# A three-block decoder layer on one core: the value bias moved from every tile's residual into the context's values, with new orders on all five engines

## The diff under test

1. `xat_residual` and its buffer `y1b` are gone. In their place POOL runs `ctx_bias(k)`, which adds the bias in place to the context's value, and `xat_out` adds `y1` itself and waits for one semaphore less.
2. The second wait is gone from `power` (all six kinds) and from `moe_add`, and the wait on `ctx_kv_ps` from `ctx_copy`. What they waited for is implied by other waits. `ffn_up` has the wait on `ffn_xT` that only `ffn_gate` had.
3. The call lists of all engines are new, and so are `HOME`, `READER` and `WEIGHTS`. The set of calls is the same but for the bias and for PE's filler: one of the two `keep_busy(1)` is a `keep_busy(3)` now. The loads at the start keep their order.

```diff
-    "scores": "3127056563626562452440236442443333403164421350137725676407743707",
+    "scores": "0365273726373350015672141753360660373026321547417161371271616214",
...
-WEIGHTS = ("w_gru", "w_qkv", "w_ox", "w_gate", "w_kq", "w_ei", "w_ej", "w_m0", "w_up", "w_out", "w_m1")
+WEIGHTS = ("w_qkv", "w_gru", "w_kq", "w_ox", "w_up", "w_ei", "w_ej", "w_m0", "w_gate", "w_out", "w_m1")
...
-            def power(src, dst, ready, k, rsd, used):
-
-                after_all(pool, (ready, k + 1), (used, k - 1))
+            def power(src, dst, ready, k, rsd):
+
+                after(pool, ready, k + 1)
...
-            def xat_residual(k):
-                b = k % 2
+            def ctx_bias(k):
                 if k == 0:
                     pool.wait_ge(S["w_small"], 48)
-                after(pool, "ffn_y1", k + 1)
-                nc.gpsimd.tensor_tensor(y1b[:, b, :], y1[:, b, :], xbv_sb[:], ALU.add).then_inc(S["xat_y1b"], 1)
+                nc.gpsimd.tensor_tensor(ctx_kv[:, k, 1, :], ctx_kv[:, k, 1, :], xbv_sb[:], ALU.add).then_inc(S["ctx_vb"], 1)
...
-                after(pool, "moe_high", k - 1)
...
-                after(act, "ctx_kv_ps", k - 1)
...
-                after(dve, "xat_y1b", k + 1)
-                nc.vector.scalar_tensor_tensor(z[:, 1, b, :], view("xat_values", k)[:, 0, :], xat_l[:, b, 1:2], y1b[:, b, :],
+                nc.vector.scalar_tensor_tensor(z[:, 1, b, :], view("xat_values", k)[:, 0, :], xat_l[:, b, 1:2], y1[:, b, :],
```

More of the change, by code:

```diff
@@ L63 @@
[L63 to L68, removed]
+    "gru_turn": "5557742323006630",
+    "w_gru": "2",
+    "gru_gates": "4351042427752152",
+    "w_kq": "2",
+    "w_ox": "0",
+    "ctx_turn": "6126400705412236",
+    "gru_turn_back": "4751662223717751",
+    "ctx_project": "3323613306167224",
+    "qkv_turn": "1735455430452333",
@@ new lines @@
+    "qk_project": "0235734775564632",
+    "w_up": "3",
+    "v_project": "6210704075575026",
+    "w_ei": "1",
+    "w_ej": "4",
+    "w_m0": "5",
+    "w_gate": "5",
+    "w_out": "7",
+    "scores": "0365273726373350015672141753360660373026321547417161371271616214",
+    "w_m1": "4",
+    "max_turn": "7664100632311634",
+    "probs": "2465425141527364666325364572630225436660606073557506537075050123",
+    "att_values": "7533177531217637",
+    "att_back": "6617154131340667",
+    "att_turn": "2245725333544654",
@@ new lines, in _ @@
+            w_up()
+            gru_turn_back(2)
+            gru_gates(4)
+            v_project(0)
+            ctx_project(3)
+            w_ei()
+            qkv_turn(1)
+            ctx_turn(4)
+            ctx_turn(5)
+            w_ej()
+            qk_project(1)
+            qkv_turn(2)
+            ctx_project(4)
+            w_m0()
+            qk_project(2)
+            gru_turn_back(3)
+            gru_turn(5)
+            gru_turn(6)
+            ctx_project(5)
+            ctx_turn(6)
@@ new lines, in _ @@
+            gru_turn_back(4)
+            gru_gates(5)
+            w_gate()
+            w_out()
+            scores(0, 0)
+            scores(0, 1)
+            ctx_turn(7)
+            scores(0, 2)
+            gru_gates(6)
+            scores(0, 3)
+            w_m1()
+            ctx_project(6)
+            qkv_turn(3)
+            v_project(1)
+            v_project(2)
+            ctx_turn(8)
+            max_turn(0)
+            qk_project(3)
+            gru_turn_back(5)
+            gru_turn(7)
@@ L1247, in _ @@
[L1247 removed]
             scores(7, 1)
[L1249 to L1261 removed]
+            scores_turned(6, 0)
+            att_values(5)
+            scores_turned(6, 1)
+            moe_turn(2)
@@ L1375, in _ @@
-            qkv_turn(11)
+            v_project(10)
+            qk_project(11)
             ffn_up(8)
             ffn_down(7)
-            qk_project(11)
+            scores_turned(9, 0)
+            gru_turn(14)
+            ffn_down(8)
+            moe_turn(6)
             qkv_turn(12)
             scores_turned(9, 1)
-            gru_turn(14)
-            ffn_down(8)
+            gru_turn_back(13)
+            gru_gates(14)
+            scores(10, 0)
+            scores_turned(9, 2)
             gru_turn(15)
-            gru_gates(14)
```

1914 lines of the change are left out of this document (925 added, 989 removed).

## The computation

```python
x = _layernorm(x + attn(x))                 # L0_attn: three residual steps
x = _layernorm(x + xattn(x, ctx, ctx, mask))# L0_xattn
x = _layernorm(x + ffn(x))                  # L0_ffn: mixture of 8 experts, best 2
# attn:  x += min_gru(rmsnorm(x)); x += causal attention, 16 heads of 8, of rmsnorm(x); x += glu_ffn(rmsnorm(x))
# xattn:
qp = einsum('bsm,nm->bsn', q, Wq); kp = einsum('bsm,nm->bsn', k, Wk)
vp = einsum('bsn,on->bso', v, Wv) + bv
w = softmax(qp @ kp.T / sqrt(128) + attn_mask)
out = w @ vp
```

## Where the time went without the edit

| | |
|---|---|
| median of three runs | 230.51 us |
| the profiled execution | 230.77 us |
| its span, first to last instruction | 229.0 us |
| mean granted clock of TensorE | 0.982 |
| PE busy | 210.0 us |
| DVE busy | 184.5 us |
| ACT busy | 171.8 us |
| POOL busy | 140.0 us |
| DMA | 20.05 MB, mean 88 GB/s |

### One profiled run, no edit

One profiled execution on the slowest core, in us unless ns is written; L12 is line 12 of the kernel. 1 busy time (PEld: TensorE's weight loads), 2 busy tenths in 40 slices (PEclk: granted clock), 3 DMA queues, 4 the chain that ended last, 5 costly groups with the idle time before them and its releaser, 6 DMA issues.

```text
span 229.0 us, 6962 instructions
## 1 busy us (share of the span) xinstructions
PE 210.0 (92%) x2169; PEld 175.6 (77%) x2169; DVE 184.5 (81%) x667; ACT 171.8 (75%) x663; POOL 140.0 (61%) x302
## 2 busy tenths in 40 slices
PE   7868989999999999999999999999999999998640
PEld 3657978899987989899788898888778898883210
DVE  2563776639787998988799899999989878999983
ACT  5867977798597898869798979985768868556530
POOL 5442553475655775856857858766665866539542
PEclk9997999999999999999999999999999999999995
DMA  4896363657454323000500254546340000000000
GB/s 102 250 261 181 87 157 106 161 130 152 113 149 100 105 51 105 5 0 21 146 4 1 67 132 134 149 110 148 107 113 9 26 17 3 16 0 13 22 20 27
DMA packets 33715, 20.05 MB, mean 88 GB/s; under 512 B 20496, under 2 KB 31248, under 8 KB 33680
## 3 DMA queue, kind: packets, MB, share of 16 engines
q1 hardware_dynamic: 32992, 19.35, 32.7%
q10 hardware_dynamic: 688, 0.26, 0.4%
HBM read 14.16 MB, written 5.24 MB: 85 GB/s over the span
## 4 chain that ended last, share of the span: by engine, by line
PE 66%; DVE 11%; issue 6%; SPq 5%; POOL 4%; DMA 4%; ACT 3%; POOLq 0%; DVEq 0%; ACTq 0%
PE ps L964 11%; PE ps L1046 7%; PE ps L929 6%; PE ps L842 6%; PE ps L987 6%; PE ps L919 5%; PE ps L897 5%; PE ps L856 4%; SPq L276 3%; PE ps L899 3%; DMA raw<-in_L_ffn_Wi_dram 3%; PE ps L876 2%; PE ps L884 2%; PE ps L953 2%; PE ps L939 1%
## 5 line engine op out<-in xcount | busy, mean ns | idle before, releaser
L2371 DVE TENSOR_REDUCE neg_max<-ps 128x4 f32<-128x512 f32 x64 | 42.7, 677 | 2.9 <-PE ps L899 2.7
L464 POOL TENSOR_TENSOR lrs<-mv,neghalf 128x1 f32<-128x1 f32 x48 | 26.1, 549 | 29.2 <-DVE mv L2416 12.2
L1705 ACT ACTIVATE probs<-ps 128x512 f32<-128x512 f32 x64 | 38.2, 608 | 1.9 <-PE ps L919 1.8
L464 POOL TENSOR_TENSOR rs<-ss,neghalf 128x1 f32<-128x1 f32 x48 | 26.9, 564 | 15.2 <-ACT junk L1623 14.5
L964 PE MATMUL ps<-xT,guT 128*128 128x128 f32 x256 | 33.7, 276 | 0.0
L964 PEld LDWEIGHTS ps<-xT,guT 128*128 128x128 f32 x256 | 31.3, 192 | 1.7 <-issue 1.0
L1046 PE MATMUL ps<-w_moe,y2T 128*128 128x512 f32 x64 | 32.4, 596 | 0.0
L523 POOL TENSOR_SCALAR_AFFINE_SELECT probs<-probs 128x600 f32<-128x600 f32 x32 | 24.2, 757 | 11.0 <-ACT probs L1705 10.5
L897 PE MATMUL ps<-k_stack,q_stack 125*128 125x128 bf16 x256 | 24.9, 219 | 0.1
L919 PE MATMUL ps<-q_stack,k_stack 128*128 128x128 bf16 x256 | 24.8, 219 | 0.1
L919 PEld LDWEIGHTS ps<-q_stack,k_stack 128*128 128x128 bf16 x256 | 18.7, 99 | 4.6 <-issue 3.3
(11 more groups left out here) (156 smaller groups left out, 587.1 us busy)
## 6 DMA issues: line engine op xcount, KB each, us to landing
q_stack<-qk_scratch SPq DMA_DIRECT2D x48, 96.0 KB
k_stack<-qk_scratch SPq DMA_DIRECT2D x48, 96.0 KB
qk_scratch<-qk_parts SPq DMA_DIRECT2D x16, 192.0 KB, 2.2
ctx_sb<-in_ctx_dram SPq DMA_DIRECT2D x4, 256.0 KB, 3.2
qk_scratch<-qk_parts SPq DMA_DIRECT2D x16, 64.0 KB, 2.5
out_dram<-x_all SPq DMA_DIRECT2D x16, 64.0 KB, 1.6
x_all<-in_x_dram SPq DMA_DIRECT2D x2, 256.0 KB, 3.0
raw<-in_L_ffn_Wi_dram SPq DMA_DIRECT2D x1, 512.0 KB, 6.1
```

What stands on the lines that cost most here:

```text
L464: nc.gpsimd.tensor_tensor(dst, src, neghalf[:], ALU.pow).then_inc(S[rsd], 1)
L1705: nc.scalar.activation(probs[:, b, n, :, :], view("probs", 4 * k + n), ACT.Exp, scale=HD ** -0.5).then_inc(S["att_p"], 1)
L2371: nc.vector.tensor_reduce(neg_max[:, b, QUARTER * n:QUARTER * n + QUARTER], view("scores", 4 * k + n), AX_X, ALU.max, negate=True).then_in ...
```

## A guess before measuring

PE was taken to bound the kernel from 40 to 204 us, DVE the end; -1.6 - 1.7 + 1.1 - 0.4 = -2.6 us gave 228.0 us against the 230.51 median. Range 225.4 to 232.0, the forecast's own 226.5 to 229.3.

## Timing with the edit

Change in run time: -1.4%.

The changed kernel takes **227.07 us** (median of 6 runs, 226.94 to 227.16) against 230.12 us for the kernel before on the same chip (6 runs, 229.55 to 231.96): a ratio of 0.9855, 95% interval 0.9819 to 0.9892. (A ratio here compares the means of those executions that lie within 1.5% of their kernel's fastest.) The change is 3.05 us faster, forecast was 2.5 us; 227.1 lies in the range, and the case "faster" came true. One thing no view of a single execution could tell: the kernel before scatters over 2.4 us in six runs (over 5 us in later ones), the changed one over 0.2 us. It took the experiments to see that this belongs to the gain.

What follows compares the result with a forecast made beforehand.

Steps and rivals of the forecast that it cites:

- the case "faster": Whole kernel: faster by more than about 0.5%, that is under 229.36 us; chance 0.60.
- The hole: PE's 1.63 us wait behind `qk_project(0)` for the experts' first weight, ahead of `w_ei`, goes: -1.6 us, other end 0.
- The slow clock: Granted clock of 0.58 from 15.5 to 19.5 us holds without the idling before it: -1.7 us, other end 0.
- rival B: Start, PE between 6 and 9 us: more idling makes the clock fall earlier and longer, 232.1 us; chance 0.13.
- The first tile: Start: POOL's patterns come behind two powers, so everything of tile 0 is later by 0.7 to 1.1 us; taken +1.1.
- The start is carried to the end: Whole kernel: PE's 3.3 us from hole and clock, and tile 0's +1.1, reach the end; argued, without rows.
- Rival A: From 40 us on: the start's gain doesn't reach the middle, only the end's 0.4 us stays, about 230.1 us; chance 0.17.
- The middle: From 40 to 204 us: PE's work the same and leads about alike, 0, with -1.5 and +1.5 as ends.
- Rival C: From 40 to 204 us: the new lists also shorten the middle, by 3 us, to 225.0 us; chance 0.08.
- The bias: POOL: sixteen adds replaced by sixteen of the same shape, five earlier near 60 us; 0, ends 0 and +1.8 us.
- the waits: Second waits left out: one already fulfilled costs nothing that shows, 0.
- The end: DVE's queue ahead of `xat_layernorm(15)` gets shorter, partly offset on PE: -0.4 us, ends -1.0 and +0.5.

Runs made afterwards that it cites:

- run 6: Changed kernel with a hole of about 1.7 us put back right behind `qk_project(0)` on PE, nothing moved: 230.68 us, ratio 0.9965.
- run 2: Kernel before with `w_ei` moved later on PE, right ahead of `w_ej`, and behind `gru_out(2)` on DVE, removing the start's hole: 230.59 us, ratio 0.9971.
- run 3: Kernel before with seven filler matmuls run on PE in the hole ahead of `w_ei`, the wait kept: 231.52 us, ratio 1.0023.
- run 1: Kernel before with only the value bias moved to the context's values, in the old places of POOL's list: 232.0 us, ratio 1.0065.
- run 4: Changed kernel with POOL's row patterns ahead of two powers and DVE's halved biases ahead of `w_qkv`: 227.43 us, ratio 0.9881.
- run 5: Changed kernel with run 4's edits, and on ACT `gru_tanh(0)` ahead of `gru_normalize(2)`: 228.90 us, ratio 0.9902.
- run 8: Kernel before with only DVE's list around `xat_layernorm(15)` in the changed kernel's order: 230.70 us, ratio 0.9993.
- run 10: Changed kernel with all the left-out second waits put back (powers and term pairs, the context's copy): 227.53 us, ratio 0.9861.
- run 11: Changed kernel without the sixteen adds of the value bias on the context's values: 227.56 us, ratio 0.9855.
- run 7: Changed kernel with DVE's list around `xat_layernorm(15)` in the order of before: 228.39 us, ratio 0.9892.
- run 9: Changed kernel with PE's last pair in the old order, `moe_experts(15, 1)` ahead of `moe_experts(15, 0)`: 228.49 us, ratio 0.9899.
- run 12: Changed kernel with steps of tile 15 moved ahead on DVE, and `moe_add(15)` ahead of tile 14's power on POOL: 229.00 us, ratio 0.9925.

## Looking back

### Why the prediction was right, and where not

*The hole, -1.6 us.* Right for the changed kernel. It is gone, and putting one of 1.72 us back costs it in full.

*The slow clock, -1.7 us.* Right in size for the changed kernel: of run 6's 3.8 us at the last `ffn_down`, 1.7 are hole, 1.7 are clock (3.4 us at half speed) and 0.25 a `qk_project(0)` that came later in that profile. Wrong in reach: it isn't a cost of the start that goes with the hole. In the old order it shows up at the end instead (the profiles of runs 2 and 3). I had read one profile as if the drop were always at 16 us; in run 1 it isn't, with the same hole. The rule that I weighed with rival B, that a slow clock is the default and activity releases it (the Trainium skill, "TensorE: Matmul & The Clock Gate", What's actually happening), fits what run 6 shows, 0.50 behind 1.72 us of idling; run 1 shows 1.00 behind 1.76 us, and run 3, with the first hole filled, 0.50 from 212 us all the same.

*The first tile, +1.1 us.* Measured 0.93 at the first tanh (8.69 against 7.76) and 1.14 at `qk_project(0)` (14.17 against 13.03). The sum had a slip: its terms give a tanh at 8.3 to 8.6 us, not 8.5 to 8.8, so that the size fits is in part luck. The chain that I gave (patterns, copy, `gruT`, biases) is there, but behind it stood a second, ACT's normalization of tile 2, and removing the first alone gave nothing (runs 4 and 5).

*The start is carried to the end.* Right in the new order, and this was the step I had called only argued: 3.6 us lost by the first scores are 3.8 at 205 us, and the 0.9 of run 5 stay 0.9. In the old order it is not so. There leads of 1.7 to 2.6 us at the first scores shrink by 0.4 to 1.4 us (runs 2, 3 and 8), where PE runs into the landing of stacks. Rival A falls for the changed kernel, but what it describes is real in the kernel that I took its rows from.

*The middle, 0.* The first scores are 1.9 us earlier and the last `ffn_down` 2.7, so the middle gave some 0.8 us, within my 1.5. Rival C would have wanted 3. But 0.8 is against a kernel that came late to the middle. Run 2, which comes early like the changed kernel, loses 0.9 there, so beside it the new middle is worth some 1.7 us (roughly, since the first scores stand at another place in the new list). That it carries a lead where the old one doesn't was in no term of mine, and no run tests its lists by themselves.

*The bias, 0, and the waits, 0.* Right for where the adds stand (runs 10 and 11). What I had not seen is that the same edit in the old places costs about 1 us, because the waiting engine changes from DVE to PE (run 1).

*The end, -0.4 us.* **This term failed in size:** 1.0 us at full clock (22.90 to 21.90 us), the edge of what I gave it, and 2.4 to 2.8 beside an old end with a slow clock. I had looked at DVE's queue. POOL's `moe_add(14)` ahead of a power (runs 7 and 8) and the swapped last pair on PE (run 9) belong to it.

In sum: forecast -2.2 up to 204 us and -0.4 behind it; measured -2.7 and -1.0 in the two profiles, -3.7 against -2.6 in all. The sign was right for the reasons given. That the size came so near is partly luck: the largest terms hold only together with a middle and an end that I had priced at nothing and at 0.4 us. The range's upper end of 229.3 for the forecast alone also doesn't follow from the ends of the terms, which give 229.5 by the middle's alone.

### What to carry to other kernels

Time an order more than once before reading causes from one profile: a kernel that scatters by 2% and one that scatters by 0.1% differ in something, here, by the profiles and the executions' clocks, in whether a slow clock still meets PE's work. Ask of a lead not only how large it is but what PE meets by being early: in the old order it met DMAs that had not landed. Price the end of a kernel by the whole chain over all its engines (which half is needed first, what stands ahead of it on each queue), not by the busiest one. And when data flow changes which engine waits for a helper, look at where in the helper's list the work stands: the same adds cost nothing early and about 1 us late. And an edit that takes one engine's list from one order and leaves another's (runs 7 and 8) measures the clash of the two as well.

### What I had not expected of the hardware

Run 3 ran at the low clock from 212 to 215 us, right after stretches in which PE was busy for 1.3 to 1.65 of each 2 us and with no hole ahead of it like the one at the start; the kernel before was busy for 1.55 to 1.76 of each 2 us from 206 to 214 us and kept its clock. Run 1 had 1.76 us of idling at the start and kept its clock; run 6 had 1.72 us and the kernel before 1.63, and both lost it. What decides between them stays open. In run 12 the apply of `xat_layernorm(15)` on DVE took 0.56 us where it took 0.32 in the changed kernel, so it ended no sooner though it had started sooner in its place; that wasn't looked into.
